# Taylor attention with tokens on the moving side, and destination scores gathered inside the second edge stage

**Profile.** The page is one execution under the profiler, slowest core; times in us unless marked ns, Lnnn a source line. Parts: engine busy times, 40 slices in busy tenths (PEclk is TensorE's granted clock), DMA queues, the critical chain, the costliest instruction groups (busy, mean ns, idle before and its releaser), DMA issues. The chain is left out here.

```text
span 5277.3 us, 61403 instructions
## 1 busy us (share of the span) xinstructions
PE 4110.5 (78%) x18636; PEld 3202.1 (61%) x18636; DVE 2393.5 (45%) x5179; ACT 1605.0 (30%) x3884; POOL 1831.8 (35%) x1861
## 2 busy tenths in 40 slices
PE   4869898998957675529996966399999566469998
PEld 3657686777734443319985732289888344337776
DVE  5733646435279996720003057322222566463333
ACT  2424343443334443114432320011111233213333
POOL 0067777777400001031110077777777100200000
PEclk8989899999977776659997989655555788779999
DMA  5046767676889999039974544344445999810000
GB/s 177 10 135 220 230 209 232 219 233 217 173 275 341 340 341 280 12 129 345 345 290 142 164 109 109 105 118 112 115 113 113 253 319 320 257 62 0 0 0 24
DMA packets 773830, 947.80 MB, mean 180 GB/s; under 512 B 190557, under 2 KB 704738, under 8 KB 766138
## 3 DMA queue, kind: packets, MB, share of 16 engines
q1 hardware_dynamic: 683634, 738.20, 43.5%
q0 software_dynamic: 81504, 196.85, 14.8%
q10 hardware_dynamic: 8496, 10.24, 0.6%
HBM read 599.63 MB, written 346.75 MB: 179 GB/s over the span
## 5 line engine op out<-in xcount | busy, mean ns | idle before, releaser
L541 PE MATMUL edges_ps_p_o<-edges_msg,edges_same 128*128 128x264 f32 x1600 | 553.2, 515 | 23.9 <-ACT edges_out L582 23.7
L541 PEld LDWEIGHTS edges_ps_p_o<-edges_msg,edges_same 128*128 128x128 f32 x1600 | 403.9, 261 | 154.7 <-ACT edges_out L582 39.3
L987 POOL DMA_INDIRECT mix_gathered<-table,idx_dst x416 | 420.6, 1011 | 139.4 <-issue 126.1
L987 POOL DMA_INDIRECT mix_gathered<-table,idx_src x416 | 415.9, 1000 | 135.7 <-issue 126.4
L731 POOL MEMSET combine_tab<- 128x6600 f32 x2 | 11.2, 5598 | 1127.0 <-POOLq L76 1127.0
L2269 PEld LDWEIGHTS tqueries_ps_y<-kv,tqueries_qq 128*128 128x128 f32 x1600 | 364.0, 333 | 15.7 <-issue 15.6
L2269 PE MATMUL tqueries_ps_y<-kv,tqueries_qq 128*128 128x33 f32 x1600 | 370.3, 397 | 0.0
L1111 PE MATMUL mix_ps_d<-mix_w,mix_hid 128*128 128x256 f32 x1600 | 362.8, 381 | 0.0
L1094 PE MATMUL mix_ps_u<-HT_m,mix_w 128*128 128x384 f32 (+1 forms) x1280 | 353.5, 435 | 0.0
L582 ACT ACTIVATE edges_out<-edges_ps_p_o 128x264 f32<-128x264 f32 x800 | 299.7, 391 | 160.1 <-PE edges_ps_p_o L541 142.9
L2406 DVE TENSOR_TENSOR tqueries_qq<-tqueries_ps_j,XN 128x512 f32<-128x512 f32 x200 | 137.9, 690 | 437.4 <-PE tqueries_ps_j L2255 436.1
(11 more groups left out here) (390 smaller groups left out, 7786.1 us busy)
## 6 DMA issues: line engine op xcount, KB each, us to landing
moe_w<-in_moe_blob SPq DMA_DIRECT2D x56, 2182.0 KB, 9.4
edges_rows_src<-src_rows SPq DMA_DIRECT2D x104, 1088.0 KB, 6.6
sums<-edges_out SPq DMA_DIRECT2D x100, 1088.0 KB, 7.4
src_rows<-mix_gathered SPq DMA_DIRECT2D x52, 1088.0 KB, 5.3
dst_rows<-mix_gathered SPq DMA_DIRECT2D x52, 1088.0 KB, 5.2
edges_rows_dst<-dst_rows SPq DMA_DIRECT2D x52, 1088.0 KB, 8.8
edges_dstb<-in_dst_row SPq DMA_DIRECT2D x104, 512.0 KB, 6.5
src_rows<-tqueries_gathered SPq DMA_DIRECT2D x35, 1088.0 KB
```

The lines of the kernel that those rows point to most:

```text
L541: pe.matmul(p_o[0:EP, c % SLOTS_O, 0:MSG], same[b][:, c, :], msg[b][:, c, :], start=True, stop=True).then_inc(s_sum, 1)
L987: pool.indirect_dma_start(got_rows[side][n % 2][:, c, :], None, table, bass.IndirectOffsetOnAxis(ap=g[name][:, at:at + 1], axis=0)).then_i ...
```

**Old kernel.**

- median of 3 runs: 5278.07 us (5274.88 to 5280.3)
- profiled execution, own time: 5279.13 us
- its span: 5277.3 us
- TensorE busy: 4110.5 us, 78%
- VectorE busy: 2393.5 us, 45%
- ScalarE busy: 1605.0 us, 30%
- GpSimd busy: 1831.8 us, 35%
- mean granted clock of TensorE: 0.815

**Reference program.**

```python
# graph attention: one table of node rows for each of 8 edge types
h_all = jnp.einsum('nf,rof->rno', x, W).reshape(r, n, h, d)
h_src = h_all[edge_type, src]
h_dst = h_all[edge_type, dst]
scores = einsum('ehd,hd->eh', h_src, attn_src) + einsum('ehd,hd->eh', h_dst, attn_dst)
scores = jnp.where(scores > 0, scores, NEG_SLOPE * scores)
amax = jnp.maximum(segment_max(scores, dst), 0.0)
w = jnp.exp(scores - amax[dst]);  w = w / (segment_sum(w, dst) + 1e-12)[dst]
out = segment_sum(h_src * w[..., None], dst)
# Taylor attention over all nodes: 8 heads of 32; qn, kn are normalised and scaled
v1 = concatenate([ones, v], axis=-1);  vN = v1 / N
kv_mod = einsum('bhni,bhnj,bhne->bhije', kn, kn, vN)
kv = einsum('bhnd,bhne->bhde', kn, vN);  vsum = sum(vN, axis=-2)
y = A * einsum('bhni,bhnj,bhije->bhne', qn, qn, kv_mod) \
    + scale**2 * Bc * einsum('bhnd,bhde->bhne', qn, kv) + scale**4 * Cc * vsum
y_norm, y = (y[..., :1], y[..., 1:]);  y = y / y_norm
out = y.reshape(B, N, H * D) @ Wproj.T + bproj
```

**Modification.** Only source rows are gathered ahead, in 9, 15 and 28 groups for the three Taylor stages (5, 12 and 35 before, of both kinds). The destination scores are gathered by GpSimd inside the second edge stage, straight into its two buffers; that stage's products with the messages are made in four pieces. The sums of pairs of keys go to 32 columns of TensorE for a head, four heads beside each other; the denominators, which the column of ones gave, come from separate sums of keys. In the queries, blocks of 512 tokens move and the sums are stationary, so that the result stands by features and is the stationary side of the last projection.

```diff
@@ gather_ahead, now gather_sources: one side
+PROJECT_GROUPS, KEYS_GROUPS = 9, 15
+            for c in range(GT):
+                pool.indirect_dma_start(got_rows[n % 2][:, c, :], None, table, ...)
@@ edges, second layer
+        if not encoded:
+            @block.gpsimd
+            def _(pool):
+                for n in range(NG):
+                    if n >= 2:
+                        gate(pool, s_chain, n - 1, s_passed)
+                    for c in range(GT):
+                        at = n * GT + c
+                        pool.indirect_dma_start(Gd[n % 2][:, c, :], None, dst_from,
+                                                bass.IndirectOffsetOnAxis(ap=g["dst1"][:, at:at + 1], axis=0)
+                                                ).then_inc(s_dst[n % 2], 16)
...
-                v.wait_ge(s_rows[b], 32 * (k + 1))
+                v.wait_ge(s_rows[b], 16 * row_loads * (k + 1))
...
+                    v.wait_ge(s_dst[b], 16 * GT * (k + 1))
                     v.tensor_tensor(alpha0[:, :, :], score(b), Gd[b][:, :, :], ALU.add).then_inc(s_chain, 1)
@@ taylor_keys (kk, ext and turn have two buffers)
+                    pe.matmul(p_ext[:, G, KK_AT:KK_AT + P], krow[0:r, b, at], krow[0:r, b, at], ...)
+                    pe.matmul(p_ext[:, G, KV_AT:KV_AT + P], krow[:, b, at], values, ...)
...
-                    pe.matmul(p_pairs[rows(h), h // 2, :], v1[:, t, h, :], kk[:, h, :, :].rearrange("p d i -> p (d i)"),
+                        mm = pe.matmul(p_pairs[j * DH:(j + 1) * DH, G, :], V[:, t, h * DH:(h + 1) * DH],
+                                       kk[:, b, h, :, :].rearrange("p d i -> p (d i)"),
...
+                v.tensor_tensor(turn[:, b, :, :], ext[:, b, :, 0:DH], ext[:, b, :, OFFSETS:], ALU.mult).then_inc(s["turn"], 1)
                 for h in range(H):
+                    last = v.tensor_tensor(kk[:, b, h, :, :], ext[:, b, h, None, 0:DH].to_broadcast([P, OFFSETS, DH]),
+                                           window(ext[:, b, h, 0:DH], OFFSETS), ALU.mult)
@@ taylor_queries: a unit is a block of 512 tokens (the last: 128) and four heads
+WIDE = 4 * P
+RING = 3
+            def select_j(u, c, j):
+                b, G, width = unit(u)
+                n = slot(("j", u, c * GH + j))
+                pe.matmul(p_j[:, n, 0:width], sel[:, c, :], qt[:, b % 2, G * GH + j, 0:width],
+                          start=True, stop=True).then_inc(s["j"], 1)
...
-                for c in range(PAIRS):
-                    mm = pe.matmul(p_y[:, h * HW:(h + 1) * HW], qq[:, h % JR, c, :], kv2[:, h * PAIRS + c, :],
-                                   start=False, stop=False, skip_group_check=True)
+            def sums(u, c):
+                b, G, width = unit(u)
+                n = u * PAIRS + c
+                pe.wait_ge(s["qq"], (n + 1) * GH)
+                for j in range(GH):
+                    mm = pe.matmul(p_y[j * DH:(j + 1) * DH, u % 2, 0:width], kv2[:, G, c, j * DH:(j + 1) * DH],
+                                   qq[:, n % SETS, j, 0:width], start=False, stop=(c == PAIRS - 1), skip_group_check=True)
+                mm.then_inc(s["sum"], 1)
...
+            def products(u, c, j):
+                v.tensor_tensor(qq[:, n % SETS, j, 0:width], p_j[:, slot_of["j", u, c * GH + j] % RING, 0:width],
+                                qi[:, u % 2, j, 0:width], ALU.mult).then_inc(s["qq"], 1)
...
+            def inverse(u):
+                v.reciprocal(rec[:, 0:width], den[:, 0:width]).then_inc(s["rec"], 1)
```

More of the change, by code:

```diff
@@ L129, in _ @@
         for n in range(count):
[L130 to L137, removed]
+            gate(sp, s_got[n % 2], (used[n % 2] + (n // 2 + 1)) * (16 * GT), s_passed)
+            sp.dma_start(rows[bass.ds((n0 + n) * GE, GE), :].rearrange("(c e) w -> e c w", e=EP),
+                         got_rows[n % 2][:, :, :]).then_inc(s_saved[n % 2], 16)
+        for b in range(2):
+            sp.wait_ge(s_saved[b], 16 * ((count + 1 - b) // 2))
         if ahead:
@@ L489, in load_rows @@
         def load_rows(sp, n, b):
-            for to, rows in ((Gs[b], src_rows), (Gd[b], dst_rows)):
+            for to, rows in ((Gs[b], src_rows), (Gd[b], dst_from))[0:row_loads]:
                 sp.dma_start(to[:, :, :], rows[bass.ds(n * GE, GE), :].rearrange("(c e) w -> e c w", e=EP)).then_inc(s_rows[b], 16)
@@ L2005, in taylor_project @@
         block = ph.open()
-        gather_ahead(ph, block, g, job, None, [])
+        gather_sources(ph, block, g, job, None, [])
         @block.tensor
@@ L2059, with taylor_keys @@
 PAIRS = OFFSETS * DH // P
-PROJECT_GROUPS, KEYS_GROUPS = 5, 12
-PER_BANK = 15
+PROJECT_GROUPS, KEYS_GROUPS = 9, 15
+GH = P // DH
+GROUPED = H // GH
 def window(x, n):
     return bass.AP(tensor=x.tensor, offset=x.offset, ap=[x.ap[0], [1, n], x.ap[1]])
[L2071 to L2078, removed]
+def taylor_keys(nc, g, w, K, V, fac, learnt, job, ahead):
+    pair_scale, valid = w
+    kv2, kv_half, kv1, kk0, k1, kv0 = learnt
+    KK_AT, KV_AT, HALF_AT, K1_AT, KV0_AT = 0, P, 2 * P, 3 * P, 3 * P + 1
     with Phase(nc, "tkeys") as ph:
[L2080 to L2090, removed]
+        ext = ph.sb("ext", [P, 2, H, DH + OFFSETS])
+        krow = ph.sb("krow", [P, 2, D])
+        turn = ph.sb("turn", [P, 2, H, DH])
+        kk = ph.sb("kk", [P, 2, H, OFFSETS, DH])
+        sums_t = ph.sb("sums_t", [P, GROUPED, OFFSETS * DH])
+        p_pairs = ph.ps("pairs", [P, GROUPED, 512])
+        p_ext = ph.ps("ext", [P, GROUPED, 512])
+        p_back = ph.ps("back", [P, GROUPED, 512])
+        names = "ahead k krow turn kk used copied back out"
         s = {n: ph.sem(n) for n in names.split()}
         block = ph.open()
-        gather_ahead(ph, block, g, job, s["ahead"], ahead)
+        gather_sources(ph, block, g, job, s["ahead"], ahead)
         ident = g["ident"]
-        def rows(h):
-            return slice(h % 2 * 64, h % 2 * 64 + HW)
         @block.tensor
@@ L2124, in _ @@
[L2124 to L2129, removed]
+                r = P if t < NT - 1 else LAST
+                b, first, last = t % 2, t == 0, t == NT - 1
@@ new lines, in _ @@
+                pe.wait_ge(s["turn"], t + 1)
+                pe.wait_ge(s["krow"], t + 1)
+                for G in range(GROUPED):
+                    at = slice(G * P, (G + 1) * P)
+                    values, one = V[:, t, at], valid[:, t:t + 1]
+                    pe.matmul(p_ext[:, G, KK_AT:KK_AT + P], krow[0:r, b, at], krow[0:r, b, at],
+                              start=first, stop=last, skip_group_check=True)
+                    pe.matmul(p_ext[:, G, KV_AT:KV_AT + P], krow[:, b, at], values, start=False, stop=last, skip_group_check=True)
+                    pe.matmul(p_ext[:, G, K1_AT:K1_AT + 1], krow[:, b, at], one, start=False, stop=last, skip_group_check=True)
+                    pe.matmul(p_ext[:, G, HALF_AT:HALF_AT + P], turn[:, b, :, :].rearrange("p h w -> p (h w)")[:, at], values,
+                              start=False, stop=last, skip_group_check=True)
+                    pe.matmul(p_ext[:, G, KV0_AT:KV0_AT + 1], values, one, start=False, stop=last, skip_group_check=True)
@@ new lines, in _ @@
+                for G in range(GROUPED):
+                    pe.wait_ge(s["kk"], t * GROUPED + G + 1)
+                    for j in range(GH):
+                        h = G * GH + j
+                        mm = pe.matmul(p_pairs[j * DH:(j + 1) * DH, G, :], V[:, t, h * DH:(h + 1) * DH],
+                                       kk[:, b, h, :, :].rearrange("p d i -> p (d i)"),
+                                       start=first, stop=last, skip_group_check=True)
+                    mm.then_inc(s["used"], 1)
@@ L2206, in taylor_queries @@
         p_t = ph.ctx.enter_context(nc.psum_tensor("tqueries_ps_t", [P, 1024], BF16))
[L2207 to L2211 removed]
+        p_j = ph.ps("j", [P, RING, 512])
+        p_m = ph.ps("m", [P, 512])
+        p_y = ph.ps("y", [P, 2, 512])
+        p_o = ph.ps("o", [P, 2, D])
+        names = ("init q hi rest mid parts turned qt i qi j qq sum lin qTs qT quad weighed halfs qqh half den dens rec y o added")
@@ L2212, in taylor_queries @@
         s = {n: ph.sem(n) for n in names.split()}
         block = ph.open()
-        DIFF = DH * SPLIT
-        gather_ahead(ph, block, g, job, None, [])
-        def passes(eng, body):
-            for j in range(U):
-                body(0, j, j)
-            with eng.Fori(1, NB - 1) as k:
-                for j in range(U):
-                    body(k * U + j, j, None)
-            for j in range(U):
-                body((NB - 1) * U + j, j, (NB - 1) * U + j)
-        def body_for(step):
-            return lambda t, j, n: step(j if n is not None and n < U else t, j, n is None or n >= 1,
-                                        n is None or n + 1 < NT, n is None or n + 2 < NT)
+        gather_sources(ph, block, g, job, None, [])
@@ new lines, in unit, with tiles_of @@
+        def unit(u):
+            c0, width = BLOCKS[u // GROUPED]
+            return u // GROUPED, u % GROUPED, width
```

(263 more changed lines are left out.)

411 lines of the change are left out of this document (147 added, 264 removed).

**Forecast.** Before: gathers bound the Taylor stages, with TensorE also full in the queries, and transfers the second edge stage. Projection -10, keys -63, queries -398, edges +52 sum to -419 us: 4860 us predicted, between 4790 and 4960.

**After the run.** Change in run time: -7.3%.

The changed kernel takes 4897.16 us (4894.92 to 4901.01, 4 runs) against 5279.18 us (5274.88 to 5284.91, 4 runs): a ratio of 0.9269, with a 95% interval from 0.9257 to 0.9281, or 382 us less. The profiled execution took 4895.04 us, its span is 4893.3 us.

What follows compares the result with a forecast made beforehand.

Steps and rivals of the forecast that it cites:

- Two equal limits in the queries: Query stage before: GpSimd gathers without a pause and TensorE is also full, 692 us of 708, at clock 0.50.
- Projection and queries: Projection stage: about 10 us less. Query stage: 310 us, 398 us less, arithmetic about 290 us level with 282 of gathers.
- Keys: Key stage: VectorE becomes the limit, 6.7 us for each of 25 tiles; 185 us expected, 63 us less.
- Edges: Second edge stage: turns from transfer-bound to gather-bound, 503 us and a start of 12 us, 52 us more.
- eight gathers take GpSimd 10.06 us a group: Second edge stage: GpSimd's time for a group, where the stage before needs 9.3 us; makes 503 us.
- The way to slower: Edge-stage gathers taking 2.5 us: 485 us above forecast; with TensorE still at half clock in queries, 5445 us; slower 0.03.

**Why the prediction was right, and where a term was not.**

The prediction was 4860 us, between 4790 and 4960; the time was 4897 us. The mechanism that carries the sum was right. That the sum came so near owes something to luck: of its terms the key stage came out 27 us better than forecast and the queries 4, the edge stage 66 worse. Part of that lies in the bounds: the prediction took the key stage and the edge stage as 248 and 463 us before, where by their first instructions they took 259 and 453.

**Two equal limits in the queries: right, and the main cause of the result.** The prediction said that in the Taylor stages GpSimd gathers without a pause, and that TensorE is full at half clock in the queries as well, and it reckoned with both taken down together. It did not say that either alone would be worth nothing, but that follows from it, and the runs showed it outright. With the new Taylor arithmetic alone, and all gathers ahead as before, the kernel took 5286.67 us against 5287.27 us: the queries' arithmetic was done after 308 us, and 406 us of gathers followed. With the move of the destination gathers into the edge stage alone it took 5333.4 us: the gathers were done after 303 us, and 400 us of TensorE followed. Only together do they take the stage from 715 to 313 us, which is more than the whole gain of 382 us.

**Projection and queries: the sizes held.** The prediction had 10 and 398 us less; the trace after shows 10 and 402. Of the queries it said that arithmetic and gathers would come out level, near 290 us; they ended at 302 and 298 us after the start of the stage. Inside the arithmetic two parts were off and made up for each other: VectorE was to be busy for 250 us and wait for some 40, but was busy for 227 us and waited for some 75. The granted clock rose as forecast, from 0.50, the lower of its two levels (1.2 GHz), all through a stage that was full of matmuls of 33 columns, to a mean of 0.89 with matmuls of 512 columns and gaps between them.

**Keys: 63 us forecast, 90 us measured.** The prediction said that VectorE would become the limit of this stage, with eight products of 695 ns and three small operations, 6.7 us, for each of 25 tiles, and that the stage would take 185 us. That step failed: VectorE was done first. The 695 ns are the mean length of one product, but the products overlap: their row in the trace of before gives 125.1 us busy for 200, which is 0.63 us each. After the change a tile takes VectorE 6.0 us (151 us busy in the stage, by 25). It was busy without a break worth naming, but its last operation ended at 3288.5 us and the last of the 120 gathers at 3296.5 us:

```profile
3287.91 0.60 DVE L2182 TENSOR_SCALAR kv<-tkeys_ps_back,pair_scale 128x384 f32<-128x384 f32 x1
...
3295.52 0.95 POOL L119 DMA_INDIRECT tkeys_gathered<-table,tkeys_gather_at  x1 [0.30 <-issue]
```

So the gathers still end the stage, by 8 us. Of the 27 us, 16 are the stage itself (169 us instead of 185), and 11 the 259 us of before that were taken as 248.

**Edges: gather-bound as forecast, but 571 us instead of 515.** The mis-sized term is "eight gathers take GpSimd 10.06 us a group". They took 10.9 us (544.5 us for 399 steps from one gather to the next, eight a group), which is 43 of the 56 us; the other 13 are the drain, 25 us from the last gather's start to the last sums, where 12 us for a start had been allowed. That the gathers set the pace was shown by leaving out every second one: the stage fell to 423 us. They are longer here than in the queries (1.040 us against 0.948) because VectorE holds them: the 118 gathers between 3640 and 4160 us that overlapped no VectorE instruction took 0.94 us in the mean. Making one of its products longer showed it by experiment: with the messages multiplied in one operation of 2.29 us instead of four, the mean gather took 1.25 us in the stage, and the kernel 4981 us instead of 4901. This also says what the four pieces are worth once gathers run in this stage: 80 us, through GpSimd. The prediction took the gather's length from a stage where VectorE's products read one operand from PSUM; in the key stage, where they read both from SBUF, the trace of before had gathers of 0.993 and 0.983 us, a hint that was not used.

**The way to slower.** The prediction feared gathers of twice the length, 2.5 us each, on the saturated queues of the edge stage. They took 1.36 us, and the queues did not stay full: the DMA share of the stage fell from 1.02 to 0.83, since the stage slowed down to the gathers' pace.

**What to carry to other kernels.**

When two engines both fill a stage, lifting one of them is worth nothing, and either change tried alone looks like a failure; look for the second limit in the same stage before judging the first. Work moved to an engine that is idle in another stage costs there what it adds to the longest engine of that stage: compare its pace with the stage's, 10.9 against 9.1 us a group here. For a serial sum, take busy time by count, not the mean length of one instruction, when instructions of one engine overlap.

**What the runs showed of the hardware.**

An indirect gather issued by GpSimd is held by a VectorE operation with both inputs in SBUF that is running when it begins: it took 0.94 us beside none, 1.42 us beside one of the four products with the messages, of 0.69 us, and 3.02 us beside the whole product in one piece of 2.29 us. The Trainium skill, SBUF — State Buffer, Who interferes with whom, says that a VectorE instruction with two inputs in SBUF contends with a GpSimd instruction that reads SBUF. The message products agree with it, if a gather, whose indices lie in SBUF, is taken as such an instruction.

Whether a gather is held depends on which of the two begins first. In the changed kernel, between 3640 and 4160 us, 35 gathers began 0.08 to 1.07 us into the comparison that makes `edges_same` (1.23 us, both inputs in SBUF); each of them ended 0.81 to 0.83 us after the comparison, and the longest took 1.96 us. Of those that began before the comparison, by up to 0.78 us, 21 found no other VectorE operation running, and they took 0.94 us. A gather that begins near the end of an operation loses nothing: 53 that began 0.60 us into a message product took 0.94 us, and 42 that began 0.08 to 0.19 us into one took 1.32 to 1.43 us. In the key stage after the change, gathers that began within 0.01 us of the start of a product of pairs took 0.94 us too, and the product some 0.73 us instead of 0.68. All this reads as if a gather needed what the operation holds only at its own start, with 0.82 us still to go behind that; no run tested that reading by itself.

The gathers of 32-byte rows showed fewer packets than rows. The software queue of the changed kernel between 3640 and 4160 us (packets, MB, share of 16 engines):

```profile
q0 software_dynamic: 12044, 1.57, 3.6%
```

In that stretch 381 gathers of 128 rows were issued, 48768 rows: about four rows, or 130 bytes, to a packet. The direct loads of the same rows before made about one small packet for each row.

VectorE's reciprocal is long: 400 columns took 2.65 us in the trace of before, and 512 columns 3.34 us in the queries after, where a product of 512 columns lasts 0.68 us. The fourteen of them are busy for 42 us of a stage of 313.
